# Attention with a head-by-head query split and the normalisation on VectorE

**Profiler page.** One profiled execution on the slowest core, in us unless ns is written; L12 is line 12 of the kernel. 1 busy time (PEld: TensorE's weight loads), 2 busy tenths in 40 slices (PEclk: granted clock), 3 DMA queues, 4 the chain that ended last, 5 costly groups with the idle time before them and its releaser, 6 DMA issues. The chain is left out here.

```text
span 1834.1 us, 33825 instructions
## 1 busy us (share of the span) xinstructions
PE 1620.9 (88%) x9858; PEld 1409.6 (77%) x9858; DVE 1138.3 (62%) x2729; ACT 851.9 (46%) x1804; POOL 732.5 (40%) x682
## 2 busy tenths in 40 slices
PE   0789895999999799999999999999699974769988
PEld 0768774888888599999999999999588852647767
DVE  7344443999995377777777777776345542644663
ACT  1021102455454388888888888887111122522110
POOL 1022113665564256556655665564232215640000
PEclk9999997999999899999999999999899987979999
DMA  3611064333443568887888788875444456920212
GB/s 109 208 46 46 25 212 164 110 120 115 126 127 133 178 208 267 281 275 253 272 280 276 249 268 279 278 254 179 144 138 143 138 197 223 355 92 1 69 51 92
DMA packets 222208, 320.02 MB, mean 174 GB/s; under 512 B 20707, under 2 KB 164739, under 8 KB 219844
## 3 DMA queue, kind: packets, MB, share of 16 engines
q1 hardware_dynamic: 201236, 244.02, 40.5%
q0 software_dynamic: 20912, 75.25, 12.3%
HBM read 265.11 MB, written 54.08 MB: 174 GB/s over the span
## 5 line engine op out<-in xcount | busy, mean ns | idle before, releaser
L1209 POOL TENSOR_SCALAR a_pn<-a_pr,a_rc 128x544 f32<-128x544 f32 x256 | 215.3, 841 | 254.3 <-DVE a_rc L1328 253.2
L1385 PE MATMUL a_oo<-a_ptm,a_vb 128*128 128x128 f32 x2048 | 275.5, 277 | 19.8 <-ACT a_ob L1233 19.8
L1385 PEld LDWEIGHTS a_oo<-a_ptm,a_vb 128*128 128x128 f32 x2048 | 251.8, 191 | 34.8 <-issue 33.3
L1258 ACT ACTIVATE a_pr<-a_sm,a_mx 128x544 f32<-128x544 f32 x256 | 191.8, 749 | 104.1 <-DVE a_mx L1319 102.5
L1319 DVE CUSTOM_DVE_ANT_0 a_sm<-a_sc,a_mask 128x544 f32<-128x544 f32 x256 | 184.8, 722 | 86.0 <-PE a_sc L116 85.7
L1302 DVE TENSOR_TENSOR a_kl<-a_kb,a_kh 128x544 fp32r<-128x544 f32 x256 | 185.0, 723 | 1.4 <-ACT a_kh L1243 0.2
L114 PE MATMUL a_sc<-a_kh,xh 128*128 128x256 f32 (+1 forms) x512 | 169.5, 331 | 10.7 <-DVE a_kl L1302 10.7
L114 PE MATMUL q_acc<-q_wh,xh 128*128 128x512 f32 x384 | 159.5, 415 | 9.7 <-POOL q_wl L895 9.3
L1243 ACT ACTIVATE a_kh<-a_kb 128x544 fp32r<-128x544 f32 x256 | 167.2, 654 | 0.0
L1091 POOL DMA_INDIRECT a_vb<-in_v_rows,a_vidx x128 | 147.6, 1153 | 25.6 <-issue 23.8
L1371 PE MATMUL a_tpm<-ident_sb,a_pn 128*128 128x128 f32 x1024 | 154.0, 273 | 1.1 <-DVE a_ptn L1285 1.0
(11 more groups left out here) (293 smaller groups left out, 3732.4 us busy)
## 6 DMA issues: line engine op xcount, KB each, us to landing
a_kb<-in_kT_pages SPq DMA_DIRECT2D x512, 128.0 KB, 4.6
qk_scr<-q_st SPq DMA_DIRECT2D x80, 256.0 KB, 2.3
gu_raw<-in_w_gu SPq DMA_DIRECT2D x33, 512.0 KB, 3.8
a_qk<-qk_scr SPq DMA_DIRECT2D x32, 512.0 KB, 6.9
o_scr<-a_ob SPq DMA_DIRECT2D x32, 512.0 KB, 4.2
wo_o<-o_scr SPq DMA_DIRECT2D x8, 2048.0 KB, 8.6
e_raw<-in_w_e SPq DMA_DIRECT2D x30, 512.0 KB, 5.9
q_raw<-in_w_qkv SPq DMA_DIRECT2D x12, 1024.0 KB, 5.4
```

The source lines that it names most:

```text
L1209: nc.gpsimd.tensor_scalar(pn[v][:], pr[v][:], rc[:, v:v + 1], 1.0, ALU.mult, ALU.mult).then_inc(normed, 1)
L1258: nc.scalar.activation(pr[v][:], sm[v][:], ACT.Exp, bias=mx[:, v:v + 1], scale=-1.0, accum_out=den[:, v:v + 1]).then_inc(exped, 1)
L1385: nc.tensor.matmul(oo[:, v, :], vb[s][:, j, h * D:(h + 1) * D], ptm[u % 4][:, j, :], start=j == 0, stop=False)
```

**Timings so far.**

- time, median of 3 (lowest, highest): 1836.33 us (1835.83, 1836.49)
- the profiled execution: its time, its span: 1835.8 us, 1834.1 us
- TensorE busy, share of the span: 1620.9 us, 88%
- VectorE busy: 1138.3 us, 62%
- ScalarE busy: 851.9 us, 46%
- GpSimd busy: 732.5 us, 40%
- mean granted clock of TensorE: 0.963
- 1000 to 1050 us (in attention): TensorE, VectorE, ScalarE, GpSimd busy: 48.65, 37.55, 41.97, 27.84 of 50 us
- same stretch: granted clock, busy share of the DMA engines: 1.00, 0.87

**Reference program.**

```python
kc = k_cache[block_table].reshape(bsz, L, HK, D)
vc = v_cache[block_table].reshape(bsz, L, HK, D)
k_all = jnp.concatenate([kc, k], axis=1)
v_all = jnp.concatenate([vc, v], axis=1)
valid_c = jnp.arange(L)[None, :] < cache_seqlens[:, None]
...
scores = jnp.einsum('bqhd,bkhd->bhqk', q, k_all) * SCALE
scores = jnp.where(valid[:, None, None, :], scores, -1e+30)
probs = jax.nn.softmax(scores, axis=-1)
o = jnp.einsum('bhqk,bkhd->bqhd', probs, v_all)
```

**Patch.** GpSimd no longer multiplies; it prepares and issues gathers only. VectorE normalises unit n-1 in place, in its step n, right behind the masked scores of unit n; the copy out of the transposes stands between the reciprocal and the multiply. The probabilities have four buffers instead of two and two. The high and low parts of the queries are made one head per unit, four and three units ahead, instead of once a batch.

```diff
-        sm, pr, pn = ([c.sb(f"a_{x}{n}", [P, KEYS]) for n in range(2)] for x in ("sm", "pr", "pn"))
+        sm, pr = ([c.sb(f"a_{x}{n}", [P, KEYS]) for n in range(k)] for x, k in (("sm", 2), ("pr", 4)))
+        Q_AHEAD, QL_AHEAD = 4, 3
 # GpSimd
-                    pool.wait_ge(inverse, n + 1)
-                    if not early(n, 2):
-                        pool.wait_ge(turned, n - 1)
-                    pool.sem_inc(cache.gate, 1)
-                    nc.gpsimd.tensor_scalar(pn[v][:], pr[v][:], rc[:, v:v + 1], 1.0, ALU.mult, ALU.mult).then_inc(normed, 1)
 # ScalarE
-                        act.wait_ge(normed, n - 1)
+                        act.wait_ge(inverse, n - 1)
+                    if not early(n, 4):
+                        act.wait_ge(turned, n - 3)
...
-                    if h == 2 and exists(n, HK):
-                        high_queries(i * 2 + (s + 1), 1 - s, i + s)
+                    if exists(n, Q_AHEAD):
+                        m, w, j = ahead(n, u, i, Q_AHEAD)
+                        high_queries(m, w // HK, w % HK, j)
+                    queries = slice(h * G, (h + 1) * G)
+                    nc.scalar.activation(qh[s][:, queries], qk[s][:, queries], ACT.Copy).then_inc(q_high, 1)
 # VectorE
+                def normalise(n, q):
+                    v = q % 2
+                    dve.wait_ge(exped, n + 1)
+                    dve.sem_inc(gate_dve, 1)
+                    nc.vector.reciprocal(rc[:, v:v + 1], den[:, v:v + 1]).then_inc(inverse, 1)
+                    if not early(n, TURN_LAG):
+                        move_new(n - TURN_LAG, (q - TURN_LAG) % 4)
+                    dve.wait_ge(inverse, n + 1)
+                    dve.sem_inc(gate_dve, 1)
+                    nc.vector.tensor_scalar(pr[q][:], pr[q][:], rc[:, v:v + 1], None, ALU.mult).then_inc(normed, 1)
...
 # in step n, behind the masked scores of unit n
+                    if not early(n, 1):
+                        normalise(n - 1, (u - 1) % 4)
                     if exists(n, LOW_AHEAD):
                         low_keys(*ahead(n, u, i, LOW_AHEAD))
...
-                    dve.wait_ge(exped, n + 1)
-                    if not early(n, 2):
-                        dve.wait_ge(normed, n - 1)
-                    nc.vector.reciprocal(rc[:, v:v + 1], den[:, v:v + 1]).then_inc(inverse, 1)
-                    if not early(n, TURN_LAG):
-                        move_new(n - TURN_LAG, (u - TURN_LAG) % 4)
...
-                    if next_batch and h == 3:
-                        low_queries(i * 2 + (s + 1), 1 - s)
+                    if exists(n, QL_AHEAD):
+                        m, w, j = ahead(n, u, i, QL_AHEAD)
+                        low_queries(m, w // HK, w % HK)
 # TensorE
                 def turn(n, u):
-                    v = u % 2
+                    v, p = u % 2, u % 4
                     pe.wait_ge(normed, n + 1)
                     if not early(n, 2):
                         pe.wait_ge(moved_m, n - 1)
                     if not early(n, 1):
                         pe.wait_ge(moved_n, n)
...
-                    nc.tensor.transpose(tpn[:, v, :], pn[v][:, CACHE:KEYS], g["ident"][:]).then_inc(turned, 1)
+                    nc.tensor.transpose(tpn[:, v, :], pr[p][:, CACHE:KEYS], g["ident"][:]).then_inc(turned, 1)
```

More of the change, by code:

```diff
@@ L1195, in step @@
                 def step(n, u, i):
-                    v, h, s = u % 2, u % HK, u // HK
-                    if h == V_FROM and not early(n, HK) and exists(n, HK):
[L1199 to L1204, removed]
-                    pool.wait_ge(inverse, n + 1)
-                    if not early(n, 2):
-                        pool.wait_ge(turned, n - 1)
-                    pool.sem_inc(cache.gate, 1)
-                    nc.gpsimd.tensor_scalar(pn[v][:], pr[v][:], rc[:, v:v + 1], 1.0, ALU.mult, ALU.mult).then_inc(normed, 1)
+                    h, s = u % HK, u // HK
+                    if h == 1 and not early(n, HK) and exists(n, HK):
+                        pool.wait_ge(mixed, i * TURN + s * HK - (HK - 1))
+                        pool.sem_inc(cache.gate, 1)
+                        cache.take_rows(pool, i * 2 + (1 + s), 1 - s)
+                    if h == V_FROM and not early(n, HK) and exists(n, HK):
+                        pool.wait_ge(mixed, i * TURN + s * HK)
+                        pool.sem_inc(cache.gate, 1)
                     if V_FROM <= h < V_FROM + VCH and not early(n, HK) and exists(n, HK):
@@ L1243, in high_keys, with high_queries @@
                     nc.scalar.activation(pages(kh[v], 0, PAGES_ALL), kb[slot][:, :, h, :], ACT.Copy).then_inc(high, 1)
[L1245 to L1250, removed]
+                def high_queries(n, s, h, i):
+                    if h == 0:
+                        act.wait_ge(qk_in[s], (i + 1) * 32)
+                    if not early(n, TURN):
+                        act.wait_ge(scored, n - (TURN - 1))
+                    queries = slice(h * G, (h + 1) * G)
+                    nc.scalar.activation(qh[s][:, queries], qk[s][:, queries], ACT.Copy).then_inc(q_high, 1)
                 def step(n, u, i):
@@ L1254, in step @@
                     act.wait_ge(shifted, n + 1)
+                    v = u % 2
                     if not early(n, 2):
-                        act.wait_ge(normed, n - 1)
-                    v = u % 2
-                    nc.scalar.activation(pr[v][:], sm[v][:], ACT.Exp, bias=mx[:, v:v + 1], scale=-1.0,
+                        act.wait_ge(inverse, n - 1)
+                    if not early(n, 4):
+                        act.wait_ge(turned, n - 3)
+                    nc.scalar.activation(pr[u % 4][:], sm[v][:], ACT.Exp, bias=mx[:, v:v + 1], scale=-1.0,
                                          accum_out=den[:, v:v + 1]).then_inc(exped, 1)
@@ L1266, in step @@
                         high_keys(*ahead(n, u, i, HIGH_AHEAD))
-                    if h == 2 and exists(n, HK):
-                        high_queries(i * 2 + (s + 1), 1 - s, i + s)
-                high_queries(0, 0, 0)
+                    if exists(n, Q_AHEAD):
+                        m, w, j = ahead(n, u, i, Q_AHEAD)
+                        high_queries(m, w // HK, w % HK, j)
+                for n in range(Q_AHEAD):
+                    high_queries(n, 0, n, 0)
                 for n in range(HIGH_AHEAD):
@@ L1302, in low_keys, with low_queries @@
                     nc.vector.tensor_tensor(pages(kl[v], 0, PAGES_ALL), kb[slot][:, :, h, :], f32(pages(kh[v], 0, PAGES_ALL)), ALU.subtract).then_inc(low, 1)
-                def low_queries(b, s):
-                    dve.wait_ge(q_high, b + 1)
-                    nc.vector.tensor_tensor(ql[s], qk[s][:], f32(qh[s]), ALU.subtract).then_inc(q_low, 1)
+                def low_queries(n, s, h):
+                    dve.wait_ge(q_high, n + 1)
+                    queries = slice(h * G, (h + 1) * G)
+                    nc.vector.tensor_tensor(ql[s][:, queries], qk[s][:, queries], f32(qh[s][:, queries]), ALU.subtract).then_inc(q_low, 1)
                 def step(n, u, i):
@@ L1339, in _ @@
                 make_mask(0, 0)
-                low_queries(0, 0)
+                for n in range(QL_AHEAD):
+                    low_queries(n, 0, n)
                 for n in range(LOW_AHEAD):
@@ L1344, in _ @@
                 unit_steps(dve, step)
+                normalise(NU - 1, (NU - 1) % 4)
                 for n in range(NU - TURN_LAG, NU):
@@ L1352, in score @@
                     pe.wait_ge(low, n + 1)
-                    if h == 0:
-                        pe.wait_ge(q_low, i * 2 + s + 1)
+                    pe.wait_ge(q_low, n + 1)
                     if not early(n, 2):
@@ L1370, in turn @@
                     for j in range(VCH):
-                        nc.tensor.transpose(tpm[v][:, j, :], pn[v][:, j * P:(j + 1) * P], g["ident"][:])
-                    nc.tensor.transpose(tpn[:, v, :], pn[v][:, CACHE:KEYS], g["ident"][:]).then_inc(turned, 1)
+                        nc.tensor.transpose(tpm[v][:, j, :], pr[p][:, j * P:(j + 1) * P], g["ident"][:])
+                    nc.tensor.transpose(tpn[:, v, :], pr[p][:, CACHE:KEYS], g["ident"][:]).then_inc(turned, 1)
                 def mix(n, u, s, h, i):
@@ L1393, in step @@
                     if not early(n, TURN_LAG):
-                        turn(n - TURN_LAG, u % 2)
+                        turn(n - TURN_LAG, (u - TURN_LAG) % 4)
                 unit_steps(pe, step)
@@ L1400, in _ @@
                     if u < TURN - MIX_LAG + TURN_LAG:
-                        turn(NU - TURN + u + (MIX_LAG - TURN_LAG), u % 2)
+                        turn(NU - TURN + u + (MIX_LAG - TURN_LAG), (u + MIX_LAG - TURN_LAG) % 4)
 def output_projection(nc, d, g, w, xt):
```

**Outcome.** New time over old: 1.0394, so slower.

The changed kernel takes 1909.67 us (median of 4 runs, 1906.89 to 1910.69) against 1836.41 us before: a ratio of 1.0394, 95% interval 1.0376 to 1.0412. The forecast was 1920 us, in a range of 1888 to 1946 us.

What follows compares the result with a forecast made beforehand. TensorE was taken to bound attention at 2.41 us an undisturbed unit; a 0.45 us stand in each made 2.88 us, 256 units 737 us, 87 us more than before. Forecast 1920 us, range 1888 to 1946.

Steps and rivals of the forecast that it cites:

- The path of the hold: In attention, TensorE's transposes wait for VectorE's small copy behind the masked scores, so TensorE stands 0.45 us in every unit.
- The terms of that path: Scores to transposes: 0.22 us hand-over, 0.65 to 0.73 masking, 0.09 reciprocal, 0.28 copy, 0.15 back to TensorE: 1.43 us.
- the hand-over of the scores: From TensorE's scores to the start of VectorE's masking in each attention unit: 0.22 us (901.82 to 902.04).
- the way back to TensorE: From the end of VectorE's small copy to TensorE's transposes in each attention unit: 0.15 us, an estimate.
- the 0.95 us of mix: TensorE's only work between scores and transpose in an attention unit, 0.95 us (901.82 to 902.77).
- the refilling of its pipeline: TensorE's pipeline refilling could change its 0.45 us stand in each attention unit by perhaps 0.1 us less or more.
- The sum: TensorE standing 0.45 us makes an attention unit 2.88 us, 256 units 737 us, 87 us more; the kernel 1920 us.
- the once-a-batch query split: In attention before, it cost 0.13 us a unit, about 33 us in all; spreading it over heads should win that back.
- GpSimd's multiply was not on the path: In attention before the change, GpSimd's multiply did not lie on the path; no size given.
- VectorE would still have less to do in a unit than TensorE: In attention, VectorE gains the normalisation, about 0.5 us, and still has less to do in a unit than TensorE.

**Why the prediction was right, and where its terms were off.**

The main cause of the 73 us is the place of one copy of 0.27 us. TensorE may transpose unit n-2 only after VectorE has copied the small transpose of unit n-3. The change moved that copy from VectorE's step n-1 to its step n, behind the masked scores of unit n, and these wait for TensorE's scores of the same step. With the copy alone put back, the changed kernel took 1814.6 us instead of 1909.67; with the late copy alone put into the kernel before, it took 1904.92 us instead of 1833.81. The net of 73 us is made of three parts. The queries split head by head, alone, take the kernel from 1833.81 to 1805.37 us; the multiply moved to VectorE on top of that, with its buffers and the new order of the gathers, gives 1814.6; the late copy on top of both gives 1909.67. So the copy's place costs 95 us and the multiply 9, and the split takes 28 off again: 76 us against these later runs of the kernel before, 73 against its 1836.41.

- The path of the hold, scores to masking to reciprocal to copy to transposes, and that it falls on every unit: right. Forecast were 0.45 us in each, measured are 0.43 (2.84 against 2.41 us from unit to unit).
- The terms of that path: close, and each a little large. In an ordinary unit of the changed kernel the hand-over of the scores takes 0.22 us, the masking 0.65 (forecast 0.65 to 0.73), the reciprocal 0.07 (0.09), the copy 0.26 (0.28) and the way back to TensorE 0.15, as estimated. That is 1.35 us where 1.43 were forecast. Less the 0.95 us of mix, TensorE stands 0.40 us, and the refilling of its pipeline, named in the forecast but not added, costs 0.03.
- The sum has slips of its own. 1.43 less 0.95 is 0.48 and not 0.45; 2.41 and 0.45 make 2.86 and not 2.88; 1836 and 87 make 1923 and not 1920. They are small against the range, but that 0.45 lies next to the measured 0.43 is luck: the terms themselves say 0.48. Measured are 2.84 us in an ordinary unit, and 2.82 on average (721.9 by 256) since the last four steps, with no scores left to compute, take 2.30 and three times 1.81 us. Attention came to 721.9 us instead of 737, the kernel to 1909.67 instead of 1920.
- That the once-a-batch query split cost the kernel before about 33 us: right in cause, a little large in what it gives back. With the split made head by head and nothing else changed, the kernel took 1805.37 us, 28 us less. In the changed kernel this gain is not to be seen, since the hold sets the pace. The kernel with the late copy alone lost only 0.36 us a batch to the old split, 12 us in all; the changed kernel saves that and pays about as much again for the reciprocal in front of the copy (0.07 us a unit by the start times, 2.84 against 2.79 us from unit to unit).
- That GpSimd's multiply was not on the path: right. The kernel that keeps it there and only splits the queries is the fastest of all, at 1805.37 us.
- That VectorE would still have less to do in a unit than TensorE: this step is the weak one. It holds in the changed kernel, where VectorE waited 105.4 us for scores. But with the hold taken away VectorE needed 2.39 us in an ordinary unit against TensorE's 2.41, and 2.80 us in the unit that also makes the mask of the next batch, where TensorE's step grew to 2.74: 1814.6 us against 1805.37 with the multiply left on GpSimd. In the better of the orders that were run, the multiply on VectorE, with the buffers and the order of gathers that came with it, costs 9 us and wins nothing.

The wait itself has a likely reason, which no run tested. Both halves of the small transpose buffer lie in one tile of 1 KB a partition (32 partitions, 2 times 128 fp32 values), and without the wait TensorE could write one while VectorE reads the other. The Trainium skill, "PSUM — Partial Sum Buffer", section "PSUM bank collisions raise a hardware error", says that two different engines must not be on the same bank and the same 32 partitions at once, even at different addresses, and that one guards by bank, not by address. No run here shows such a collision; what the runs show is the price of the wait when the reader comes late. Giving each half a bank of its own, so that the wait could be one unit looser, was not tried.

**What to carry to other kernels.**

Where engines walk a pipeline in fixed orders, note for each instruction which step of the other engine it depends on, and what it is queued behind. Moving a 0.27 us copy by one step behind something that waits for the other engine made a ring out of two independent lags and cost 0.38 to 0.43 us in nearly every one of 256 units. Before work is moved to an engine, add up its whole unit with the waits on its own results, and the instructions that come once a batch: an engine level with the bottleneck on average already holds it up.

**What the runs showed of the hardware that was not expected.**

A wait of VectorE for its own reciprocal is not free by these start times. Start to start, the multiply follows the reciprocal after 0.30 us where nothing stands between them (903.83 to 904.13, copy put back), while the copy, which needs nothing of it, follows after 0.07 us (902.09 to 902.16, the change as made). With the copy in between, the multiply starts after 0.31 us all the same (902.09 to 902.40). So between the two the copy takes no time of VectorE's own, and elsewhere it takes 0.20 us (902.79 to 902.99). The change bought those 0.20 us with 0.43 us of TensorE. That it is the wait, and not the multiply as such, was not tested by a run without it, but rows of the kernel with the copy put back put idle time down to the reciprocal:

```profile
911.61 0.50 DVE L1296 TENSOR_SCALAR a_pr<-a_pr,a_rc 128x544 f32<-128x544 f32 x1 [0.15 <-DVE a_rc L1293]
```

The Trainium skill, "VectorE: DVE Perf Modes", section "The DRAIN you can't avoid", states for a chain of eight copies that a semaphore after each costs nothing extra. For a result of one column, which the next instruction waits for, these traces show a cost, 0.30 against 0.07 us, and the measurement decides.

The multiply of 128x544 took 0.50 us while the subtraction of two tensors of that shape took 0.72 us. The same page, section "Mode 2×_2P — use both read ports for one tensor", says that an fp32 operation with one tensor in SBUF can run at twice the rate, and one with two tensors can't. The trace agrees in direction only: the one is 0.22 us shorter, which is not half.
